# Seven of twenty-five gather groups of a graph network moved from one-hot products to GpSimd row gathers

## The edit

The first 7 of the 25 groups have no expand and no eviction any more. For each of their 14 half groups (units) of a chunk GpSimd gathers 128 rows of 512 bytes from `hrows` by an indirect DMA into a ring of eight buffers `Gr`, with indices made once from the tables. TensorE places them as before, spread over the body behind the 18 groups that are left. The table `adj_e` has 36 slots in place of 50, and its building has five units in place of seven. The chunk's own gather of spilled edges is issued between units 3 and 4 of the next chunk. The rows of the first 14 chunks have a semaphore of their own.

```diff
+    GQ = 7
+    NU = 2 * GQ
+    GRING = 8
+    XQ = list(range(GQ, NQ))
+    NX = len(XQ)
+    XS = 2 * NX
...
+        Gr = [words(at + a * P, P).bitcast(F16) for a in range(GRING)]
...
+        def units_after(x):
+            first, end = (NU * (x - LAG)) // (NX - LAG), (NU * (x - LAG + 1)) // (NX - LAG)
+            return range(first, end)
...
-        UNITS = [(a, min(a + 8, SLOTS)) for a in range(0, SLOTS, 8)]
-        DVE_U = [0, 2, 4]
+        UNITS = [(a, min(a + 8, XS)) for a in range(0, XS, 8)]
+        DVE_U = [0, 2]
...
-                for n in range(TOTAL):
+                def gather_spilled(n):
                     s, c = n // NCH, n % NCH
                     if c == 0 and s > 0:
-                        pool.wait_ge(rows_stored, 16 * n)
+                        pool.wait_ge(low_stored, 16 * s * LOW)
+                        pool.wait_ge(rows_stored, 16 * s * (NCH - LOW))
                     if n > 1:
                         pool.wait_ge(r_done, n - 1)
                     nc.gpsimd.indirect_dma_start(G[n % 2], None, hrows[s % 2],
                                                  bass.IndirectOffsetOnAxis(ap=idx_tab[:, c:c + 1], axis=0)).then_inc(gathered[n % 2], 16)
+
+                pool.wait_ge(idx_ready, 1)
+                for n in range(TOTAL):
+                    s, c = n // NCH, n % NCH
+                    if c == 0 and s > 0:
+                        pool.wait_ge(low_stored, 16 * s * LOW)
+                    for u in range(NU):
+                        q = n * NU + u
+                        if u == GRING // 2 and n > 0:
+                            gather_spilled(n - 1)
+                        if q >= GRING:
+                            pool.wait_ge(rows_placed, q - GRING + 1)
+                        nc.gpsimd.indirect_dma_start(Gr[q % GRING], None, hrows[s % 2][0:GQ * 4 * P, :],
+                                                     bass.IndirectOffsetOnAxis(ap=idx_rows[:, c, u:u + 1], axis=0)).then_inc(rows_gathered[q % GRING], 16)
+                gather_spilled(TOTAL - 1)
...
+                def place_rows(n, k):
+                    q, u = n * NU + k, k % 2
+                    pe.wait_ge(rows_gathered[q % GRING], 16 * (q // GRING) + 16)
+                    o = o8[n % 2]
+                    for j in range(4):
+                        mm = pe.matmul(R[n % 2][32 * j:32 * j + 32, u * CW:(u + 1) * CW], lhsT=o[:, k * P + 32 * j:k * P + 32 * j + 32],
+                                       rhs=Gr[q % GRING], start=False, stop=False, skip_group_check=True)
+                    mm.then_inc(rows_placed, 1)
...
-                    for g in range(NG):
+                    for x in range(NX):
...
-                            place(n, ph, g - LAG)
+                            place(n, x - LAG)
+                            for k in units_after(x):
+                                place_rows(n, k)
```

More of the change, by code:

```diff
@@ L61, in build_fast @@
     EW = SLOTS * P
-    NG = NQ
     LAG = 3
     RING = 4
-    assert NG % RING == 1
+    GQ = 7
[4 more added lines that the diff above has]
+    XS = 2 * NX
+    XW = XS * P
     KEEP = 8
@@ L70, in build_fast @@
     hrows = [nc.dram_tensor(f"fast_hrows_{a}", (NPAD, 2 * H), F16, kind="Internal").ap() for a in range(2)]
-    adj_e = nc.dram_tensor("fast_adj_e", (NCH * P, EW), U8, kind="Internal").ap()
+    adj_e = nc.dram_tensor("fast_adj_e", (NCH * P, XW), U8, kind="Internal").ap()
     adj_o = nc.dram_tensor("fast_adj_o", (NCH * P, EW), U8, kind="Internal").ap()
@@ L111, in words @@
             return ring[:, at:at + count]
-        eb = [words(a * EW // 4, EW // 4) for a in range(2)]
-        ob = [words((2 + a) * EW // 4, EW // 4) for a in range(2)]
+        eb = [words(a * XW // 4, XW // 4) for a in range(2)]
+        ob = [words(XW // 2 + a * EW // 4, EW // 4) for a in range(2)]
         e8 = [t.bitcast(F8) for t in eb]
         o8 = [t.bitcast(F8) for t in ob]
-        at = EW
+        at = (XW + EW) // 2
         Gx = [words(at + a * CW, CW).bitcast(F16) for a in range(RING)]
@@ L121, in build_fast @@
         at += 2 * P
+        Gr = [words(at + a * P, P).bitcast(F16) for a in range(GRING)]
+        at += GRING * P
         hs = [words(at + a * 64, 64) for a in range(2)]
@@ L131, in build_fast @@
         at += 2 * CW
+        idx_rows = words(at, NCH * NU).rearrange("p (c k) -> p c k", k=NU)
+        idx_at = at
+        at += NCH * NU
         assert at <= 12832
@@ L175, in build_fast @@
         locd = words(TAB + NCH * SLOTS, NCH * SLOTS // 2).bitcast(F16)
+        idx_f = words((XW + EW) // 2 + RING * CW + 2 * P, NCH * NU).bitcast(F32).rearrange("p (c k) -> p c k", k=NU)
+        assert TAB <= idx_at and idx_at + NCH * NU <= TAB + NCH * SLOTS and NCH * NU <= GRING * P
         NKEY = NCH
@@ L212, in build_fast @@
         loc = sb("loc", [P, NCH], F32)
+        quad_f = sb("quad_f", [P, NU], F32)
+        rows_from = sb("rows_from", [P, 1], F32)
+        rows_from_i = sb("rows_from_i", [P, 1], I32)
         iota_i = words(12832 - CW, CW)
@@ L317, in build_fast @@
         gathered = [step_sem("gathered_0", "gathered_0_0"), step_sem("gathered_1", "gathered_1_0")]
+        rows_gathered = [sem(f"rows_gathered_{a}") for a in range(GRING)]
+        rows_placed = sem("rows_placed")
+        idx_ready = sem("idx_ready")
+        low_stored = sem("low_stored")
         hs_ready = step_sem("hs_ready", "counts_ready")
@@ L351, in build_fast, with evacuated @@
         LS = [list(range(a, min(a + 4, L))) for a in range(0, L, 4)]
[L353 to L358, removed]
-            else:
-                eng.wait_ge(evac_d, n * len(DVE_G) + (DVE_G.index(g) + 1))
+        DVE_X = [x for x in range(NX) if x % 3 == 1]
+        ACT_X = [x for x in range(NX) if x % 3 != 1]
+        def evacuated(eng, n, x):
+            if x in ACT_X:
+                eng.wait_ge(evac_a, n * len(ACT_X) + (ACT_X.index(x) + 1))
+            else:
+                eng.wait_ge(evac_d, n * len(DVE_X) + (DVE_X.index(x) + 1))
+        def units_after(x):
+            first, end = (NU * (x - LAG)) // (NX - LAG), (NU * (x - LAG + 1)) // (NX - LAG)
+            return range(first, end)
         def run_step(s, body):
@@ L373, in build_fast @@
         TOTAL = STEPS * NCH
-        UNITS = [(a, min(a + 8, SLOTS)) for a in range(0, SLOTS, 8)]
-        DVE_U = [0, 2, 4]
+        LOW = 2 * GQ
+        UNITS = [(a, min(a + 8, XS)) for a in range(0, XS, 8)]
+        DVE_U = [0, 2]
         ACT_U = [v for v in range(len(UNITS)) if v not in DVE_U]
@@ L434, in store_rows @@
                     sp.dma_start(hrows[(s + 1) % 2][c * CW:(c + 1) * CW, :].rearrange("(t p) k -> p t k", p=P),
-                                 hr[:, (s + 1) % 2, 2 * c:2 * c + 2, :]).then_inc(rows_stored, 16)
+                                 hr[:, (s + 1) % 2, 2 * c:2 * c + 2, :]).then_inc(low_stored if c < LOW else rows_stored, 16)
                 FIRST = (STEPS - 1) * NCH
@@ L463, in _ @@
                         if n > 0:
-                            sp.wait_ge(expanded, n * NG)
+                            sp.wait_ge(expanded, n * NX)
                         load_e(n + 1)
@@ L479, in _ @@
                 store_out(TOTAL - 1)
-                sp.wait_ge(rows_stored, 16 * FIRST)
+                sp.wait_ge(rows_stored, 16 * (STEPS - 1) * (NCH - LOW))
+                sp.wait_ge(low_stored, 16 * (STEPS - 1) * LOW)
                 for b in range(2):
@@ L582, in _, with evacuate @@
             with act.If(fast > 0):
-                def evacuate(n, ph, g):
-                    b = (ph + g) % RING
-                    act.wait_ge(expanded, n * NG + (g + 1))
+                def evacuate(n, x):
+                    b = (n * NX + x) % RING
+                    act.wait_ge(expanded, n * NX + (x + 1))
                     nc.scalar.copy(Gx[b], X[b]).then_inc(evac_a, 1)
@@ L606, in body @@
                     m = number(s, base - 1, i)
-                    ph = (s * NCH + base) % RING
                     begun = not (s == 0 and base == 0)
-                    for g in ACT_G:
-                        if g == 14 and begun:
+                    for x in ACT_X:
+                        if x == 11 and begun:
                             gate_r(m)
                             gate_z(m)
-                        if g == 17 and begun:
+                        if x == 14 and begun:
                             gate_n(m)
-                        evacuate(n, ph, g)
+                        evacuate(n, x)
                     if begun and not (s == STEPS - 1 and base > 0):
@@ L740, in _ @@
                         at = (k - first) * P
-                        mm = pe.matmul(pairs[n % 3][:, at:at + P], lhsT=locd[:, c * SLOTS + k:c * SLOTS + k + 1].to_broadcast([P, P]),
+                        col = c * SLOTS + NU + k
+                        mm = pe.matmul(pairs[n % 3][:, at:at + P], lhsT=locd[:, col:col + 1].to_broadcast([P, P]),
                                        rhs=ident_h[:], start=True, stop=True)
@@ L759, in _, with expand @@
```

(84 more changed lines are left out.)

## The program it belongs to

```python
row, col = src, dst
h = maximum(layernorm(x), 0)
def step(h):
    messages = h[col] @ W_msg.T + b_msg
    agg = segment_sum(messages, row, num_segments=N)
    gi, gh = agg @ W_ih.T + b_ih, h @ W_hh.T + b_hh
    r, z = sigmoid(i_r + h_r), sigmoid(i_z + h_z)
    n = tanh(i_n + r * h_n)
    return (1 - z) * n + z * h
out = x + step applied five times to h
```

## The kernel as it stood

| what | value |
|---|---|
| time, median of 3 runs | 5078.88 us (5077.59 to 5086.01) |
| span of the profiled execution | 5070.9 us |
| busy over the span | PE 88%, DVE 68%, ACT 62%, POOL 5% |
| granted TensorE clock, 1,900 to 2,700 us | 1.00 |
| granted TensorE clock, 980 to 1,080 us | 0.83 |
| chain that ended last | PE 76%, DVE 17%, issue 3%, ACT 2% |
| expand products (L767) | 49,000, in two rows of 1257.6 and 1255.1 us busy |
| place products (L780) | 49,000, 2484.4 us busy |
| ScalarE evictions (L586) | 4,165, of 589 ns |
| VectorE evictions (L1149) | 1,960, of 685 ns |
| ScalarE in the table stage (L575), 8 slots | 196, of 988 ns |
| plain DMA queues / indirect queue, share of 16 engines | 31.9% / 2.5% |

### Profiler output for the unedited kernel

How to read it: one execution, slowest core, us unless ns; L and a number is a source line. 1 busy time by engine, 2 the same in 40 slices (tenths; PEclk the granted TensorE clock), 3 DMA queues, 4 the chain that set the end, 5 groups by cost and what they waited for, 6 DMA issues and landing times.

```text
span 5070.9 us, 240232 instructions
## 1 busy us (share of the span) xinstructions
PE 4481.1 (88%) x112184; PEld 3634.4 (72%) x112185; DVE 3431.0 (68%) x6216; ACT 3127.1 (62%) x6118; POOL 236.2 (5%) x254
## 2 busy tenths in 40 slices
PE   3656377779999999999999999999999999999998
PEld 1324366558778887888787888787878887878887
DVE  6899877756666666666666666666666666666665
ACT  5500377766666666666666666666666666666665
POOL 0000000000000000000000000000000000000000
PEclk8879688889999999999999999999999999999999
DMA  2000334343333333333343333433333434443443
GB/s 88 1 1 2 103 160 165 156 152 126 125 127 128 128 127 117 124 128 128 128 128 113 127 128 129 127 128 127 126 114 128 128 128 130 136 135 131 135 129 107
DMA packets 227225, 601.41 MB, mean 119 GB/s; under 512 B 23316, under 2 KB 143425, under 8 KB 225966
## 3 DMA queue, kind: packets, MB, share of 16 engines
q1 hardware_dynamic: 217950, 566.55, 31.9%
q0 software_dynamic: 8272, 19.43, 2.5%
HBM read 467.05 MB, written 118.84 MB: 116 GB/s over the span
## 4 chain that ended last, share of the span: by engine, by line
PE 76%; DVE 17%; issue 3%; ACT 2%; DMA 1%; DVEq 1%; SPq 0%; POOL 0%
PE f_ps_c L780 25%; PE f_ps_a L767 13%; PE f_ps_b L767 13%; PE f_ps_d L727 4%; PE f_ps_d L812 3%; DVE f_ring L977 2%; PE f_ps_d L806 2%; PE f_ps_c L799 2%; PE f_ps_d L807 2%; PE f_ps_d L808 2%; PE f_ps_d L814 2%; PE f_ps_d L813 2%; DVE f_ring L1116 2%; DVE f_ring L1157 2%; DVE f_ring L1159 2%
## 5 line engine op out<-in xcount | busy, mean ns | idle before, releaser
L780 PE MATMUL f_ps_c<-f_ring 128*32 128x256 f16 x49000 | 2484.4, 273 | 52.8 <-issue 42.3
L586 ACT CAST f_ring<-f_ps_a 128x512 f16<-128x512 f32 x2083 | 1182.1, 589 | 683.4 <-PE f_ps_a L767 673.2
L586 ACT CAST f_ring<-f_ps_b 128x512 f16<-128x512 f32 x2082 | 1181.1, 589 | 664.7 <-PE f_ps_b L767 653.8
L780 PEld LDWEIGHTS f_ps_c<-f_ring 128*32 128x32 fp8e4 x49000 | 1349.6, 97 | 201.2 <-issue 65.7
L767 PE MATMUL f_ps_a<-f_hr,f_ring 128*32 128x256 f16 x24504 | 1257.6, 274 | 34.9 <-issue 24.4
L767 PE MATMUL f_ps_b<-f_hr,f_ring 128*32 128x256 f16 x24496 | 1255.1, 274 | 24.7 <-issue 23.4
L1149 DVE CAST f_ring<-f_ps_a 128x512 f16<-128x512 f32 x980 | 671.4, 685 | 553.9 <-PE f_ps_a L767 552.1
L1149 DVE CAST f_ring<-f_ps_b 128x512 f16<-128x512 f32 x980 | 671.4, 685 | 544.5 <-PE f_ps_b L767 542.8
L767 PEld LDWEIGHTS f_ps_a<-f_hr,f_ring 128*32 128x32 fp8e4 x24504 | 672.5, 97 | 162.2 <-issue 142.6
L767 PEld LDWEIGHTS f_ps_b<-f_hr,f_ring 128*32 128x32 fp8e4 x24496 | 669.2, 97 | 149.9 <-issue 139.2
L506 POOL DMA_INDIRECT f_ring<-fast_hrows,f_idx_tab x245 | 231.0, 943 | 4760.4 <-PE f_ps_c L789 3470.4
(11 more groups left out here) (256 smaller groups left out, 5179.3 us busy)
## 6 DMA issues: line engine op xcount, KB each, us to landing
f_ring<-fast_adj_e SPq DMA_DIRECT2D x245, 800.0 KB, 5.0
f_ring<-fast_adj_o SPq DMA_DIRECT2D x245, 800.0 KB, 7.3
fast_adj_o<-f_ring SPq DMA_DIRECT2D x49, 800.0 KB, 3.4
fast_adj_e<-f_ring SPq DMA_DIRECT2D x49, 800.0 KB, 3.4
f_ring<-fast_deg SPq DMA_DIRECT2D x245, 128.0 KB, 7.2
fast_hrows<-f_hr SPq DMA_DIRECT2D x196, 128.0 KB
fast_hrows<-f_hr SPq DMA_DIRECT2D x1, 6272.0 KB, 24.4
f_ring<-in_x_dram SPq DMA_DIRECT2D x48, 128.0 KB, 7.2
```

The lines of the kernel that those rows point to most:

```text
L586: nc.scalar.copy(Gx[b], X[b]).then_inc(evac_a, 1)
L780: pe.matmul(R[ph % 2][32 * j:32 * j + 32, u * CW:(u + 1) * CW], lhsT=o[:, k * P + 32 * j:k * P + 32 * j + 32], rhs=kept[:, u * CW:(u + 1) ...
```

## Expected

TensorE bounds the kernel before; GpSimd's gathers were to become the bound. Steps begin at 1033 us, plus 245 × 19.2 = 4704 us and a 50 us tail: 5787 us, settled at 5770 us, range 5610 to 6050.

## Timing with the edit

New time over old: 1.2268, so slower.

| | before | after |
|---|---|---|
| median | 5082.44 us (5077.59 to 5092.68, 4 runs) | 6237.31 us (6233.74 to 6239.15, 4 runs) |
| span of the profiled execution | 5070.9 us | 6231.9 us |
| first gather of spilled rows starts | 1097.7 us | 950.7 us |
| one chunk, from gather to gather of spilled rows | 16.08 us | 21.55 us |
| from the last such gather to the end | 49 us | 23 us |

The kernel is slower by the factor 1.2268 (95% interval 1.2238 to 1.2298). A chunk after is (6209.3 − 950.7) / 244 = 21.55 us. The span's difference adds up: 244 × (21.55 − 16.08) = +1334 us in the bodies, −147 us ahead of the first spilled gather, −26 us at the end, together +1161 us.

The account below looks back on a forecast made before the run.

Parts of the forecast that it names:

- GpSimd's rate: GpSimd's queue: 14 row gathers added per chunk, fifteen at 1.25 us need 18.75 us, so GpSimd becomes the bound; slower 0.90.
- The strongest way to the other side: GpSimd's gathers: the 0.30 us gap vanishes in a stream, fifteen need 14.1 us, kernel ends near 4685 us; faster 0.09.
- the term for waits on the ring: GpSimd between gathers: ring waits add a little to 1.25 us, so 1.28 us each, 19.2 us per chunk.
- The table stage: Building the tables before the steps: ScalarE keeps 20 of 26 slots, saving about 1.5 us per 49 chunks, counted as 65 us.
- What the expands give back: TensorE in each chunk: seven of 25 expands go at 0.22 us each, 1.5 us per chunk, about 375 us over 245.
- the evictions off the path: ScalarE and VectorE in each chunk: they lose seven evictions, which were off the path, so no gain was counted.

## Looking back

### Why the prediction had the right cause and the wrong size

The prediction said slower, by GpSimd's rate, with 5770 us (5610 to 6050). It was slower, by GpSimd, but 6237.31 us lies outside the range. Where it came from:

- **Main cause.** The change adds 14 gathers to the one that a chunk had, on GpSimd's one queue. Gathers start 1.25 us apart, 0.94 us of instruction and 0.30 us between, so 15 take 18.75 us where a chunk had taken 16.08 us. The kernel after shows the same 1.25 us in long streams. The excess is (18.75 − 16.08) × 244, some 650 us of the bodies' 1334 us; the other half is the block on the ring told below, which also sits on this queue. With half of the gathers left out and each gathered buffer placed twice, so that TensorE's work stayed as it was, the kernel took 4384.04 us, below the 5059.29 us of the kernel before on that chip.
- **The strongest way to the other side**, that the 0.30 us would vanish in a stream, did not happen: it stands before every gather that nothing else delays. The Trainium skill, Perfetto Trace Analysis, section DMA Instruction — SWDGE (GPSIMD), says that the profile's window has no start marker and closes once the last DSP (a processor inside GpSimd) has generated its descriptors. By that rule the length of the row is not the whole cost of a gather, and the trace agrees: 0.94 us long, 1.25 us from start to start, and for the spilled rows 3.7 us to landing.
- **The failed step** was the term for waits on the ring: 1.28 us per gather, 19.2 us per chunk, because the ring of eight "mostly covers" the landing. It measured 21.55 us. The prediction compared the ring with one gather's landing (three to seven gathers) and did not lay out when TensorE frees the buffers. The spilled rows of a chunk are gathered behind four units of the next; TensorE's weight loads wait 5.45 us per chunk for them. Then TensorE places them, does two groups, the first unit, the sums' transpose, three gate products and a third group, and only then the second unit, 4.7 us after the spilled rows in the chunk that starts near 2,505 us. Meanwhile the ring's eight buffers are full, and GpSimd stands idle 2.65 us per chunk, which nothing makes up, as it is the bound. Gathering the spilled rows first took a chunk to 19.0 us (5607.92 us in all); leaving the order alone and making the ring 11 deep took it to 19.1 us (5644.69 us). Either way the 19.2 us of the forecast is what the chunk costs once the block is gone. The block is worth 6237 − 5608, about 630 us, or 2.65 × 244, about 650 us, by the trace (the two times come from two comparisons, in which the kernel before differs by 0.5%). That is more than the miss of 467 us.
- **TensorE's clock** was not in the sum. It fell to a mean of 0.88 in the bodies: after the idle stretch of about 4 us, work that had started every 0.22 us starts every 0.43 us, the 1.2 GHz level (granted clock 0.50 in the first 2 us after the wait) against 2.4 GHz. The Trainium skill, TensorE: Matmul & The Clock Gate, Part 1 (What's actually happening), has these two states and ties the higher one to activity; the trace agrees. But with the ring 11 deep the clock was 0.89 and the block was gone, so the lower clock lengthened TensorE's side and did not set the period once GpSimd could run ahead. How much it added to the 2.65 us with the ring of eight is open.
- **The table stage** was sized at 65 us, from 988 ns for eight slots, 1.5 us per table chunk. The 988 ns is no time of eight slots: it is the mean of three instructions of eight slots and one of two. In the rows below, before and after, eight slots are the 1148 ns and two slots the 507 ns. By these, with two passes, ScalarE's slots shrink by about 1.8 us per table chunk; and 1.5 × 49 is 73, not 65. The first gather started 170 us earlier (927.6 us against 1097.7 us). By ScalarE's table instructions a table chunk went from (1087.2 − 584.5) / 49 = 10.3 us to (918.2 − 583.8) / 49 = 6.8 us; this miss hid part of the other one. ScalarE's busy time per table chunk fell from 8.0 to 6.2 us, which is those 1.8 us; the rest was idle time that shrank, from 2.3 to 0.6 us. With three groups taken out, a table chunk took 9.6 us; ScalarE has 28 of the slots there, against 26 before and 20 with seven, and was busy for 8.2 us of it. What the idle time waited for was not followed.
- **What the expands give back** was sized at 0.22 us each, the distance from one product group to the next. It was more: 2.14 us for seven (with the gathers halved) and 0.87 us for three (with three groups gathered), about 0.3 us each. A part is a wait that the prediction put at nothing when it called the evictions off the path: before, the weight loads of the placing stood idle 69.1 us, 0.28 us per chunk, until an eviction of VectorE ended, and with the gathers halved no such wait is listed. With three groups gathered it is still there (75.2 us), so it does not explain that case. The rest was not separated.

ScalarE's instructions of the table stage, before and after (ns min/median/max, first and last start, forms):

```profile
L575 ACT ACTIVATE f_ring<-f_hr,f_cols x196: 507/1148/1152, 584.5 to 1087.2; 128x1024 uint8<-128x1024 f16 x147, 128x256 uint8<-128x256 f16 x49
```

```profile
L617 ACT ACTIVATE f_ring<-f_hr,f_cols x147: 721/1148/1151, 583.8 to 918.2; 128x1024 uint8<-128x1024 f16 x98, 128x512 uint8<-128x512 f16 x49
```

The two stretches of the table stage, before and after: busy time of PE, PEld, DVE, ACT and POOL, granted clock, DMA share, GB/s.

```profile
600.00:1080.00 480.00, 352.79 (x3506) 287.41 (x3504) 349.09 (x277) 373.23 (x463) 0.00 (x0) 0.83 0.42 167
```

```profile
600.00:900.00 300.00, 222.75 (x2728) 201.77 (x2728) 277.00 (x220) 273.23 (x353) 0.00 (x0) 0.98 0.54 216
```

ScalarE is busy 78% of the first and 91% of the second, and TensorE's clock is higher in the second.

### What to carry to other kernels

Price an engine that issues gathers by the distance from start to start of two that nothing separates, not by the length of its row, and multiply by the number per round: 15 × 1.25 us did not fit into 16 us, while 7 × 1.25 us did, and there the same exchange was worth 5%. When a new engine becomes the bound, write down for one round when each buffer of its ring is freed, not only how long one transfer takes: a gather that the consumer needs first belongs first in the queue, or the ring must be deep enough to outlast the consumer's longest stretch without a release.

### What the runs showed of the hardware

- A gather of 128 rows of 512 bytes is 0.94 to 0.95 us long in 93% of the 3,675 cases after the change, and the next one starts 0.30 us later at the soonest, also with the DMA engines' mean share at 0.53. The other gathers take up to 1.17 us. In the stretch from 1,100 to 4,200 us 92 gathers are longer than 1.0 us, and every one of them overlaps VectorE's product and addition that make the new h (L1248, L1250). With the spilled rows gathered first, 59 of 93 such gathers overlap those two. That VectorE is the cause was not tested.
- A gather of spilled rows lands in 3.7 us at the median after the change and in 6.6 us before it. Before, it was issued behind the loads of two 800 KB matrices, 0.06 us after the second at the median; after, behind the load of one matrix of 576 KB, 1.4 us after it.
- TensorE's granted clock rose in the table stage from 0.83 to 0.98 while its busy share hardly moved (352.79 of 480 us, 73%, and 222.75 of 300 us, 74%), so the busy share of a page does not tell the clock.
